# Value matmuls of two chunks in one odd step, and three points for turns and MLP events

### Which function is being tuned?

```python
h = layer_slice[x]                                  # 8 x 2048 x 64
n = layernorm(h)
c_q, c_kv = n @ Wq_comp, n @ Wkv_comp
q = concat([c_q @ Wqc, rope(c_q @ Wqr)])
k = concat([c_kv @ Wkc, rope(c_kv @ Wkr)])
h = h + softmax(mask(q @ k.T / 8)) @ (c_kv @ Wv)
f = relu(layernorm(h) @ Wi.T + bi)                  # 128 hidden
for l in range(2):
    f = relu(f @ Ws[l].T + bs[l] + f @ Wr[l, e].T + br[l, e] + f)   # expert e per 256 tokens
h = h + f @ Wo.T + bo
```

### What does the change do?

The tables of turns and MLP events are numbered in half steps h, four to a pair of steps. Before, h was step h // 2, point h % 2, with the value matmuls of one chunk between the two points of every step. After, a pair of steps has one point in the even step (h % 4 = 0) and three in the odd one. Value matmuls stand in odd steps only: chunk s - 3 ahead of the odd step's second point, chunk s - 2 ahead of its third. Where the second point has an event, that event stands between the two. The maxima of a sequence are made one in an even step and three in an odd one, from step 10 on; in an odd step two of them are borrowed from S. The mT turns go to half steps 25, 33, 45 and 60 (before 25, 32, 44 and 59). ScalarE and VectorE follow the same points.

```diff
--- before.py
+++ after.py
@@ -79,13 +79,17 @@
 
-MT_AT = (12.5, 16, NS + 2, NS + 9.5)
-T_STEADY = ([(3 * c + 4, 0, "xT", c) for c in range(BLOCKS)] + [(3 * c + 5, 0, "proj", c) for c in range(BLOCKS)]
-            + [(3 * c + 7, 1, "qkT", c) for c in range(BLOCKS)]
-            + [(int(s), int(s % 1 > 0), "mT", c) for c, s in enumerate(MT_AT)])
+MT_AT = (25, 33, 2 * NS + 5, 2 * NS + 20)
+def slot(h):
+
+    return h // 4 * 2 + (h % 4 > 0), max(h % 4 - 1, 0)
+
+
+T_STEADY = [(*slot(h + d), k, c) for c, h in enumerate(MT_AT) for k, d in (("xT", 6 * c + 8 - h), ("proj", 6 * c + 10 - h),
+                                                                            ("qkT", 6 * c + 15 - h), ("mT", 0))]
 T_OPEN = [(0, 0, "xT", 0), (1, 0, "proj", 0), (2, 0, "qkT", 0), (3, 0, "xT", 1), (4, 0, "proj", 1), (5, 0, "qkT", 1),
           (6, 0, "xT", 2), (7, 0, "proj", 2), (8, 0, "qkT", 2), (9, 0, "mT", 0), (9, 1, "xT", 3), (10, 1, "proj", 3),
-          (11, 0, "mT", 1), (NS, 0, "qkT", 3), (NS + 4, 1, "mT", 2), (NS + 9, 1, "mT", 3)]
+          (11, 0, "mT", 1), (NS, 0, "qkT", 3), (NS + 4, 2, "mT", 2), (NS + 9, 2, "mT", 3)]
 NORM_AT, ROWS_AT = (1, 4, 6, 8), (3, 5, 8, 10)
 
 
@@ -100,10 +104,7 @@
 OPENING = sum(1 for e in T_ALL if e[0] == -1)
 
 
-MAX_AT = {11: 3, 12: 1,
-          13: 2, 14: 3, 15: 3,
-          16: 2, 17: 3, 18: 2, 19: 3, NS: 1, NS + 1: 1,
-          NS + 2: 2, NS + 3: 1, NS + 4: 2, NS + 5: 2, NS + 6: 2, NS + 7: 3, NS + 8: 3, NS + 9: 1}
+MAX_AT = {s: 3 if s % 2 else 1 for s in range(10, NS + 10)}
 MAX_OPEN = {8: 4, 9: 4, 10: 4, NS: 3, NS + 1: 3, NS + 2: 3, NS + 3: 3,
             NS + 4: 2, NS + 5: 3, NS + 6: 3, NS + 7: 3, NS + 8: 3, NS + 9: 2}
 assert all(sum(table.values()) == NM for table in (MAX_AT, MAX_OPEN))
@@ -116,15 +117,15 @@
 
 
 F_EVENTS = sorted(
-    [(h // 2, h % 2, "attn", i) for i, h in enumerate((8, 16, 2, 4))]
-    + [(min(h + 2 * j, 2 * NS - 1) // 2, min(h + 2 * j, 2 * NS - 1) % 2, k, c) for c, h in enumerate((19, 22, 29, 32))
+    [(*slot(h), "attn", i) for i, h in enumerate((8, 16, 2, 4))]
+    + [(*slot(min(h + 2 * j, 2 * NS - 1)), k, c) for c, h in enumerate((19, 22, 29, 32))
        for j, k in enumerate(("x2T", "in", "mlp0", "mlp1", "out")) if (j, c) != (0, 0)]
     + [(10, 0, "x2T", 0)])
 NF = len(F_EVENTS)
 USES = ("x2T", "in", "mlp0", "mlp1", "out")
 
-F_SEVENTH = sorted(F_EVENTS + [(15, 0, "own", 2)])
-F_LAST = [(1, 1, "x2T", 0), (1, 1, "x2T", 1), (2, 0, "attn", 3), (2, 0, "in", 0), (2, 0, "in", 1), (2, 1, "mlp0", 0),
+F_SEVENTH = sorted(F_EVENTS + [(15, 1, "own", 2)])
+F_LAST = [(1, 2, "x2T", 0), (1, 2, "x2T", 1), (2, 0, "attn", 3), (2, 0, "in", 0), (2, 0, "in", 1), (2, 1, "mlp0", 0),
           (2, 1, "mlp0", 1), (3, 0, "x2T", 2), (3, 0, "mlp1", 0), (3, 1, "in", 2), (3, 1, "mlp1", 1), (4, 0, "x2T", 3),
           (4, 0, "mlp0", 2), (4, 1, "in", 3), (5, 0, "out", 0), (5, 0, "mlp1", 2), (5, 1, "mlp0", 3), (6, 0, "out", 1),
           (7, 0, "mlp1", 3), (7, 1, "out", 2), (8, 0, "out", 3)]
@@ -330,10 +331,14 @@
             return ([(n, b + 1, False) for n in piece_at(b + 1, s)] if prepares else []) + (
                 [(n, b, True) for n in piece_at(b, NS + s)] if attends else [])
 
+        def early(todo):
+
+            return min(2, (len(todo) + 1) // 2) if len(todo) > 1 else 0
+
         def borrowed(b, s):
 
             todo = pieces(b, s)
-            return todo[:(len(todo) + 1) // 2] if len(todo) > 1 else []
+            return todo[:early(todo)]
 
         first_banks = [S[1][:, 0:QB], S[1][:, QB:2 * QB], M[:, :], S[0][:, 0:QB], S[0][:, QB:2 * QB]]
 
@@ -625,9 +630,9 @@
 
                     nc.scalar.activation(prob[s % PBUF][:, first:end], S[s % 2][:, first:end],
                                          ACT.Exp).then_inc(p_ready, 1)
-                for point in range(2):
+                for point in range(3):
                     lb, _, ls = lagging(b, par, s, LAG)
-                    if point == 1 and exists(lb) and ls in LAST:
+                    if point == 2 and exists(lb) and ls in LAST:
 
                         act.wait_ge(p_used, NS * lb + ls + 1)
                         nc.scalar.activation(YS[:, :], Y[:, :], ACT.Copy).then_inc(y_free, 1)
@@ -839,13 +844,13 @@
                 if attends:
                     scores(b, par, s)
                 todo = [(n, nb, par if left else 1 - par) for n, nb, left in pieces(b, s)]
-                half = (len(todo) + 1) // 2
-                for point in range(2):
-                    if point == 1:
-                        lb, lpar, ls = lagging(b, par, s, LAG)
+                half = early(todo)
+                for point in range(3):
+                    if point and s % 2:
+                        lb, lpar, ls = lagging(b, par, s, LAG + 2 - point)
                         if exists(lb):
                             values(lb, lpar, ls)
-                    now = todo[half:] if point else todo[:half]
+                    now = (todo[:half], [], todo[half:])[point]
                     if now:
                         piece(*now.pop(0), b, s)
                     for (k, c, nb) in t_events(b, s, point):
@@ -1067,9 +1072,9 @@
                     dve.wait_ge(ln_sq[0], nb - 1)
                     sums(0, 1, xn[1][:, :, :])
                 todo = pieces(b, s)
-                half = (len(todo) + 1) // 2
-                for point in range(2):
-                    for n, nb, _ in (todo[half:] if point else todo[:half]):
+                half = early(todo)
+                for point in range(3):
+                    for n, nb, _ in (todo[:half], [], todo[half:])[point]:
                         reduce_piece(n, nb, b, s)
                     if point == 0 and s == 9 and before and not is_last(b):
                         dve.wait_ge(ln_h, b)
```

### Where does the old version spend its time?

One profiled execution on the slowest core, in us unless ns is written; L12 is line 12 of the kernel. 1 busy time (PEld: TensorE's weight loads), 2 busy tenths in 40 slices (PEclk: granted clock), 3 DMA queues, 4 the chain that ended last, 5 costly groups with the idle time before them and its releaser, 6 DMA issues.

```text
span 650.3 us, 9289 instructions
## 1 busy us (share of the span) xinstructions
PE 596.7 (92%) x2926; PEld 377.7 (58%) x2926; DVE 365.5 (56%) x866; ACT 332.7 (51%) x537; POOL 317.6 (49%) x369
## 2 busy tenths in 40 slices
PE   0477889989999999999999999999999999999998
PEld 0354544556666566655666566655666566655566
DVE  5576746884457635674357625674357625477222
ACT  5222334445664565455664465445664565445555
POOL 5775453586526843576526853576614520143011
PEclk9997999999999999999999999999999999999999
DMA  6553455105531345106530345206530235200211
GB/s 86 69 120 98 126 117 117 29 6 141 135 65 16 69 105 147 34 10 140 131 70 14 72 97 145 43 9 136 129 76 10 57 83 141 45 17 17 82 34 49
DMA packets 52721, 50.16 MB, mean 77 GB/s; under 512 B 26114, under 2 KB 37186, under 8 KB 52674
## 3 DMA queue, kind: packets, MB, share of 16 engines
q1 hardware_dynamic: 48578, 45.37, 27.0%
q0 software_dynamic: 4096, 4.20, 7.5%
HBM read 7.47 MB, written 4.19 MB: 18 GB/s over the span
## 4 chain that ended last, share of the span: by engine, by line
PE 82%; DVE 8%; issue 4%; DVEq 2%; ACT 2%; POOL 2%; DMA 0%; ACTq 0%; POOLq 0%
PE Y L727 19%; PE S L708 10%; PE S L709 9%; PE F L824 8%; PE M L782 8%; PE S L782 5%; PE T L753 5%; PE F L829 4%; PE F L802 4%; PE T L758 2%; PE F L810 2%; DVE pm L1024 2%; POOL G L492 1%; DVEq L940 1%; DVE M L1021 1%
## 5 line engine op out<-in xcount | busy, mean ns | idle before, releaser
L626 ACT ACTIVATE prob<-S 128x1024 f32<-128x1024 f32 (+2 forms) x160 | 143.3, 896 | 155.4 <-PE S L709 152.8
L727 PE MATMUL Y<-prob,X 128*64 128x512 f32 (+3 forms) x640 | 159.2, 555 | 0.0
L492 POOL DMA_INDIRECT G<-in_table,rows_all x128 | 126.8, 991 | 32.8 <-issue 24.9
L708 PE MATMUL S<-Q,K 128*128 128x512 f32 (+1 forms) x320 | 129.1, 408 | 11.5 <-DVE pm L1024 4.5
L709 PE MATMUL S<-Q,K 128*128 128x512 f32 (+1 forms) x320 | 116.2, 367 | 0.0
L1024 DVE TENSOR_REDUCE pm<-S 128x1 f32<-128x512 f32 x104 | 70.3, 686 | 42.0 <-PE S L782 41.7
L1024 DVE TENSOR_REDUCE pm<-M 128x1 f32<-128x512 f32 x88 | 60.7, 690 | 57.4 <-PE M L782 57.0
L708 PEld LDWEIGHTS S<-Q,K 128*128 128x128 f32 x320 | 60.6, 189 | 34.6 <-issue 20.4
L782 PEld LDWEIGHTS M<-K,Q 128*128 128x128 f32 x145 | 27.4, 189 | 85.9 <-DVE pm L1024 38.4
L782 PE MATMUL M<-K,Q 128*128 128x512 f32 (+2 forms) x145 | 68.3, 471 | 0.8 <-DVE pm L1024 0.8
L613 ACT ACTIVATE hid<-F,wexp 128x256 f32<-128x256 f32 x112 | 46.9, 470 | 39.7 <-PE F L824 39.5
(11 more groups left out here) (144 smaller groups left out, 832.1 us busy)
## 6 DMA issues: line engine op xcount, KB each, us to landing
K<-QKh SPq DMA_DIRECT2D x64, 128.0 KB, 2.4
Q<-QKh SPq DMA_DIRECT2D x64, 128.0 KB, 2.4
wexp<-experts SPq DMA_DIRECT2D x60, 129.0 KB, 2.1
K<-QKl SPq DMA_DIRECT2D x32, 128.0 KB, 2.4
Q<-QKl SPq DMA_DIRECT2D x32, 128.0 KB, 2.5
H<-G SPq DMA_DIRECT2D x8, 512.0 KB, 3.3
out<-O SPq DMA_DIRECT2D x32, 128.0 KB, 1.9
G<-in_table,rows_all POOLq DMA_INDIRECT x128, 3.7
```

Of the source, the lines that this page charges most:

```text
L492: nc.gpsimd.indirect_dma_start(out=G[nb % 2][:, t, :], out_offset=None, in_=table_rows, in_offset=bass.IndirectOffsetOnAxis(ap=rows_all[:, ...
L626: nc.scalar.activation(prob[s % PBUF][:, first:end], S[s % 2][:, first:end], ACT.Exp).then_inc(p_ready, 1)
L708: nc.tensor.matmul(dst, K1[par][:, ks], Q1[par][:, qs], start=True, stop=False)
L727: ins = nc.tensor.matmul(Y[D * half:D * half + D, q0:q0 + w], X[par][:, part[0], :], prob[s % PBUF][:, col:col + w], start=first and not ( ...
```

### How long did it take before?

| | |
|---|---|
| time, three runs | 651.0 us (650.1 to 653.3) |
| the profiled execution | 652.11 us, its span 650.3 us |
| TensorE matmul busy | 596.7 us (92%) |
| VectorE, ScalarE, GpSimd busy | 365.5, 332.7, 317.6 us |
| chain that ended last | PE 82%, DVE 8%, issue 4% |
| value matmuls (L727) | 640 records, 159.2 us busy |
| mean granted TensorE clock | 0.994 of full speed |

### What was predicted before the run?

The prediction took TensorE, busy 70.66 of 72 us an iteration, as the bound and summed 651 - 5 (adjacent value groups) + 13 (shared turns) + 4 (borrowed maxima) + 4 (F events, turn after qkT) + 2 (first sequence) = 669 us, range 655 to 680.

### Faster or slower?

The kernel now needs 6.6% more time.

The changed kernel took 694.5 us (693.4 to 695.5) against 650.8 us before; the ratio is 1.066, with a 95% interval of 1.064 to 1.068. The profiled execution has a span of 693.2 us, 42.9 us more than before.

What follows compares the result with a forecast made beforehand.

Steps and rivals of the forecast that it cites:

- TensorE is the bound, and every wait put into it is paid: Whole kernel: TensorE is busy 70.66 of an iteration's 72 us, so every microsecond it waits or is spared is the kernel's.
- Two turns in one half step: Half steps 33 and 20: second turn through T waits for ScalarE's exp and copy; 13 waits, 13 us more.
- Two groups of value matmuls side by side: Half steps 6 and 18: adjacent groups spare one end and one start, 0.3 us each; 5 us less in all.
- Matmuls for borrowed maxima wait for the exp of the step before: Steps 1 and 7: borrowed pieces wait some 0.4 and 0.1 us; 4 us more in all.
- MLP events in F, and the turn after qkT, have one piece less ahead of them: One piece less between them and their release: about 0.5 us an iteration, 4 us more in all.
- with no other engine above 41.00: Each iteration: TensorE sets the end, busy 70.66 of 72 us, while no other engine is busy above 41.00.
- Borrowed maxima of the first sequence: First sequence, even steps: scores needing their bank closely follow both borrowed pieces; 2 us more.
- The way to the other side: Groups save 0.3 us every odd step, T waits fall into existing waiting: 640 us; chance of over 0.5% faster 0.12.

### Why was the prediction right on the side and wrong in size?

The prediction was 669 us with 655 to 680; the direction and one mechanism held, and the loss was 43.6 us instead of 18. Main cause of the outcome: TensorE, which sets the time, waits 5.7 us more in a later iteration (intervals 79.3 instead of 73.4 us). VectorE frees the PSUM tiles F and M and the borrowed halves of S too late, 3.9 us of waits in an iteration; and two turns through the one tile T share a half step in two places, 2.0 us. With nothing but two of VectorE's sums moved behind its borrowed maxima the kernel went from 694.5 to 674.8 us; with the turns apart as well, to 667.6 us, against 651.8 us for the kernel before in the same rounds. What the new table of maxima and the new places of the value matmuls cost, each by itself, stays open.

- **TensorE is the bound, and every wait put into it is paid.** Right. With the turns apart alone the kernel took 685.8 us, and the interval of an iteration fell by 1.8 us where 2.0 us of waits had been taken out.
- **Two turns in one half step: the second waits until ScalarE, after the exp, has copied the first; 1.0 us at each of 13 places, 13 us.** Right for the changed kernel: 1.06 us six times and 0.92 us seven times, 12.8 us. The row that it was read from gives 0.87 us (326.94 to 327.81), not 1.0, so the close fit is partly luck. Moving the turns apart gave back 8.7 us, and the same sharing, put alone into the kernel before, cost 9.2 us.
- **Two groups of value matmuls side by side save 0.3 us, in two of ten odd steps, 5 us in all.** The count was right; the size was right for one pair and high for the other. In step 9 two full groups side by side took 1.87 us and one alone takes 1.01 us, so the pair saves about 0.15 us. In step 3 the pair took 1.26 us (378.86 to 380.12), and its two groups apart took 1.01 and 0.59 us before, so it saves about 0.33 us. Together that is an estimate of 4 us in the kernel. The changed kernel's timeline of TensorE in step 9:

```profile
319.93 1.94 PE L732 MATMUL Y<-prob,X 128*64 128x512 f32 x8
321.80 0.50 PE L787 MATMUL M<-K,Q 128*128 128x512 f32 x1
```

- **Matmuls for borrowed maxima wait for the exp of the step before: 4 us.** 2.7 us measured, 0.36 us an iteration in step 1; the wait of 0.1 us in step 7 is not recorded.
- **MLP events in F, and the turn after qkT, have one piece less ahead of them: 4 us.** Wrong in cause and size. The wait in F was one of 1.58 us an iteration and it was not a piece less that made it: VectorE stood at a sum that waited for ScalarE, then took two maxima, and only then freed F. The turn after qkT waited 0.53 us once in an iteration; before, such turns waited 0.29 and 0.41 us, so it cost nothing more.
- **The step that failed: "with no other engine above 41.00".** From a busy time of 41 of 72 us I took it that VectorE needs no look of its own, and summed TensorE's program against ScalarE. But VectorE goes through its own program in order too. Its sums of 1.2 us and the wait of 0.90 us in front of one stand ahead of the maxima that TensorE needs back. The change brought these maxima together, two borrowed in one odd step, and took away what stood between. The waits of S, M and F for VectorE rose from 8.4 to 31.7 us in the kernel. Of the 3.9 us of a later iteration my sum had at most the 0.5 us for events in F and a turn, for another reason. In step 3 it looks like this in the changed kernel:

```profile
299.19 0.48 PE L787 MATMUL S<-K,Q 128*128 128x512 f32 x1
...
299.84 1.22 DVE L944 TENSOR_REDUCE stat<-H 128x16 f32<-128x1024 f32 x1
...
301.14 0.17 DVE L947 TENSOR_SCALAR stat<-stat 128x16 f32<-128x16 f32 x1
301.23 1.28 DVE L1029 TENSOR_REDUCE pm<-S 128x1 f32<-128x512 f32 x2
...
302.65 0.47 PE L713 MATMUL S<-Q,K 128*128 128x512 f32 x1 [1.41 <-DVE pm L1029]
```

  The second borrowed matmul was done by 299.7; its maximum came at 302.5, behind the sum over H1.

  One of the three waits, the 0.89 us of M, is not from a sum. It stands behind an addition of VectorE that took 2.08 us instead of 0.42 because an instruction of GpSimd ran at the same time: five such additions, five such waits, and in the one later iteration whose addition took 0.42 us there was none.

- **Borrowed maxima of the first sequence: 2 us.** Mis-sized: the interval of that sequence grew by 8.4 us, with waits of 2.00, 3.58 and 1.30 us for borrowed maxima. Part of it is again VectorE's order: with its normalisation for the next sequence moved to the ends of the steps, in the kernel that has the turns apart and the sums later, the time fell from 667.6 to 661.5 us. The rest was not told apart; TensorE's clock has a part in it (0.94 of full speed instead of 0.98 in that interval).
- **The way to the other side, that waits for T fall into time that TensorE would have waited anyway.** Refuted twice, by the 8.7 us that came back when they were taken out and by the 9.2 us that they cost alone in the kernel before.

### What carries over to other kernels?

When the order of work is changed on an engine that is full, follow every buffer from its use to its release on the engine that releases it, in that engine's own order: what stands ahead of the release there counts, and a busy share of half says nothing on it. Two users of one bank need between them the time of the copy and of whatever the copying engine does first, here about 1 us of TensorE's work; a group of matmuls that seems freely placed may be what hides such a release. Before a schedule is judged, move the neighbour's long instructions behind the short ones that free a buffer: here that was worth 19.7 us of 694.5.

### What did the runs show of the hardware?

TensorE's clock fell after waits that were not long. In the changed kernel TensorE waits 3.58 us until 79.75; the windows that follow (columns: us, busy time and count of PE, PEld, DVE, ACT, POOL, then granted clock, DMA share, GB/s):

```profile
76.00:80.00 4.00, 0.42 (x3) 0.28 (x2) 3.70 (x9) 0.66 (x1) 3.49 (x5) 1.00 0.22 19
80.00:82.00 2.00, 2.00 (x6) 1.13 (x5) 0.26 (x2) 0.69 (x1) 0.32 (x1) 0.59 0.13 11
82.00:84.00 2.00, 2.00 (x6) 0.40 (x6) 1.03 (x2) 0.34 (x1) 0.00 (x0) 0.56 0.00 0
84.00:86.00 2.00, 2.00 (x13) 1.33 (x14) 0.62 (x1) 1.17 (x3) 0.00 (x0) 1.00 0.00 0
```

For some 4 us the granted clock is near the lower of its two levels (1.2 GHz), and a group of values there took 1.91 us instead of 1.08. The same followed the wait of 2.60 us that ends at 143.7 (0.73, then 0.59) and, with the value matmuls of the even chunks put back into their even step, the one of 2.03 us in a later iteration (0.51 and 0.64 in the two windows of 2 us behind it). With the turns apart and the two sums later it followed a wait of 1.70 us, which ends at 141.2 (0.76, then 0.50). It did not follow the waits of 1.43 and 1.58 us, nor one of 1.98 us in the kernel before (1.00 in the windows behind it). The length of the wait alone does not decide it: behind a wait of 2.0 us in the first sequence, which ends at 68.5, the changed kernel shows 0.90, 0.50 and 0.74 in three windows of 2 us, and with the turns apart the same wait was followed by 1.00 and 1.00. So a wait can cost more than its length: in the first two intervals TensorE is busy 3.1 us longer than before for the same work, at a mean clock of 0.94 and 0.98 instead of 0.98 and 1.00. The Trainium skill, TensorE: Matmul & The Clock Gate, Part 1 on the clock gate, says that the default state is throttled and that activity releases it; the rows agree, as the clock comes back to 1.00 at 84 us while TensorE is busy.

An addition of VectorE, H1 plus att, took 2.08 us (374.07 to 376.15) where its usual time is 0.42; GpSimd's normalisation of X, 1.88 us long, had begun at 373.99, and the addition ended 0.28 us after it. The timeline of the changed kernel:

```profile
373.99 1.88 POOL L523 TENSOR_TENSOR X<-xn,stat 128x1008 f32<-128x1008 f32 x1 [1.49 <-PE Y L732]
374.07 2.08 DVE L1101 TENSOR_TENSOR H<-att,H 128x256 f32<-128x256 f32 x1
```

At 295.91 the addition began 0.22 us ahead of GpSimd's instruction and took 0.42 us. The Trainium skill, SBUF — State Buffer, section "SBUF: two separate sides", says that an instruction of VectorE with two inputs in SBUF and one of GpSimd that reads SBUF share a pair of ports, and that whichever starts first has it for its whole instruction; the trace agrees. The kernel before has such long additions too (1.77 us at 347.56, with no wait of TensorE behind it). In the changed kernel the addition stands ahead of the maximum for which TensorE then waits 0.89 us: the additions of 2.08 us at 134.7, 216.6, 374.1, 453.3 and 532.6 are each followed by such a wait, the one of 0.42 us at 295.91 by none. With the two sums later the addition at 367.67 began as GpSimd's instruction ended (367.76), took 0.43 us, and the wait was gone.
